# First group's setup rearranged: table loads split, engine orders and banks changed, ten products of zeros put ahead, and two products swapped in each steady period

## The chip, the cores and the metric

One core of a Trainium2 chip runs the kernel. The metric is device time in microseconds (us), the median of three runs. The engines are named as in the profile: PE is TensorE (PEld its weight loads), DVE VectorE, ACT ScalarE, POOL GpSimd and SP the engine that only issues DMAs. ACT issues a few DMAs too, at the start; `ACTq` and `SPq` are those issues.

## What is computed

Four residual steps are applied to `x`, 32 sequences of 128 tokens with 128 features. The first adds an adapter of rank 16 and an embedding, both picked by a language number. The second is attention with 16 heads of 8 features from each token of a side input `s` over the 128 tokens of `x` and over the token itself. The third and fourth are mixtures of feed-forward nets (128 to 512 to 128), with a softmax gate over their outputs.

```python
x = x + _L0_cond_ref(x, language_ids, lora_A, lora_B, lang_embed)   # adapter + embedding
x = x + _L1_cond_ref(x, s, seq_len, Wq, bq, Wk, bk, Wv, bv, Wo, bo, b_prev, b_self)
x = x + _L2_cond_ref(x, type_label, wi, wo, swi, swo, g1, g2)       # 1 expert + 2 shared
x = x + _L3_cond_ref(x, type_idx, ...)                              # 2 experts + 3 shared

# of _L1: one softmax over 128 masked keys and the token's own key
query = seq2 + b_self
key = jnp.concatenate([seq1 + b_prev, seq2 + b_self], 1)
value = jnp.concatenate([seq1, seq2], 1)
score_prev = jnp.einsum('bhqd,bhkd->bhqk', q, k[:, :, :l1]) * SCALE
score_self = (q * k[:, :, l1:]).sum(-1, keepdims=True) * SCALE
```

## The kernel before

The 32 sequences go in 8 groups of 4 (`NB`). A tile of a group is 128 features by 4 sequences by 128 tokens, 512 columns. Every engine runs its own list of steps, and all lists come from one schedule written out by hand: `START` for the first group, whose attention has nothing beside it; `SECOND` for the feed-forward nets of group 0 with the attention of group 1; `STEADY`, six times, for each further period of 32 feed-forward units with the next group's attention laid between them; and `LAST`. An entry such as `a("half", 3)` calls the step `half` on each engine that has one, in the order of the list. An engine works strictly in that order, and waits on semaphores for what other engines give.

The first group's way is this. SP issues the loads of `x`, `lora_a`, `lora_be`, `wraw` (the four attention weights), `s`, and then five small and five large late loads (the shared feed-forward weights). ACT issues `langs`, `lens`, `const` (identity, masks, key numbers), `labels` and `vec` (the biases). On DVE nothing starts until all four tables have landed. Then:

- `lora1`, `lora2`: PE multiplies `lora_a`, DVE keeps each sequence's language in `adapt`, PE multiplies `lora_be`, and DVE adds the sum to `x0`, which gives `x1`. Between the two, DVE turns weights into another order (`natural`: `wn`, `perm`), makes the head masks and the low parts `w_lo` and `s2_lo`.
- `split_x`, `split_s`: a product of full precision is made of three cheaper ones, `hi*hi`, `lo*hi` and `hi*lo` (`hi_passes`, `lo_pass`; lines 623, 624 and 628). ACT rounds to the high part and DVE subtracts for the low part.
- `biases`: five small products and three DVE instructions into `bias`. They write bank 0, from which the self keys are made too.
- `proj`, `proj_v`: the keys of `x1` (bank 3), self keys (bank 0), queries (bank 2) and values; ACT copies each out with its bias. DVE puts the first key in the padded places and multiplies the keys by four head masks (`k_heads`, line 1220).
- `self`: DVE makes `k_self` = q times the self key, PE sums it over each head (line 685), ACT copies it out as `s`.
- `half` 0 to 7: raw scores of sequence `k // 2` in halves (line 711), of which DVE takes maxima (`M`, `m_nat`, line 1237); `pair_exp`, `pair_t`, `pair_max`, `pair_heads` carry the maxima of two sequences to where the exponent needs them.
- `E`, `X`, `AV`: scores again in the other direction minus the maximum (lines 749 and 758), the exponential (`probs`, line 986) and the product with the values (line 775).

ACT's list between is `first_q` (four head masks times `q`), `high_w` 0 and 1 (high parts of shared weights), `pair_exp`. In a steady period the gate of the third step runs among the attention: `hid`, `logit`, `soft`, `mix2` (12 DVE instructions, line 1340) give the tile from which `f1` unit 12 starts (line 825).

Of the kernel before, what the change touches and what calls it, by code (L numbers as in the profile page):

```python
# [112 lines left out]
def heads(step, name):  # L113
# [4 lines left out]
START = [a("load"), a("consts"), a("load_s"), a("lora1"), a("stage"), a("natural"), a("split_s"),  # L118
         a("lora2"), a("split_x"), a("biases"), a("proj"), a("proj_v", 0), a("proj_v", 1), a("self"), p("load"),
         *heads(a, "first_q"),  # L120
         *[a("half", k) for k in range(4)], a("M", 0), a("half", 4), a("M", 1), a("half", 5), a("high_w", 0), a("high_w", 1),
# [8 lines left out]
         p("lora1")]  # L130
# [12 lines left out]
     24.5: [a("rec", 2), a("rec", 3)], 25: [a("att", 1), p("load_s"), p("lora1")], 26: [a("wo")],  # L143
# [12 lines left out]
     11: [a("E_keys", 2), f("hid", 0), a("E_max", 2), a("X", 4), f("logit", 0), a("X", 5), f("soft", 0), a("AV", 0), f("mix2"),  # L156
          a("E", 3), a("X", 6), a("AV", 1)],
     12: [p("load"), a("X", 7), a("fin", 0)], 13: [f("split3")], 14: [a("AV", 2)], 14.5: [a("rec", 0), a("rec", 1)],
     15.5: [a("AV", 3), a("att", 0)], 16.5: [a("fin", 1)], 17: [a("rec", 2)], 17.5: [a("rec", 3)],
     18.5: [a("att", 1), p("load_s"), p("lora1")], 19.5: [a("wo")],   # L160
# [13 lines left out]
def cond_resid_kernel(nc, xT, sT, lens, labels, langs, loraA, loraBe, wqkvo, vecs, shared, experts2,  # L174
# [8 lines left out]
    with ExitStack() as ctx:  # L183
# [108 lines left out]
        lora_in = sem("lora_in")  # L292
        tables_in = sem("tables_in")
# [8 lines left out]
        setup_dve = sem("setup_dve")  # L302
        setup_nat = sem("setup_nat")
        setup_act = sem("setup_act")
# [25 lines left out]
        act_first_q = sem("act_first_q")  # L330
        pe_pair = sem("pe_pair")
# [37 lines left out]

        pool_vpad = sem("pool_vpad")  # L370
# [7 lines left out]
        WEIGHTS = [(lora_be[:], loraBe), (wraw[:], wqkvo)]  # L378
        TABLES = [(ints[:, 2], langs), (ints[:, 0], lens), (const[:], consts), (ints[:, 1], labels)]
# [63 lines left out]
        def value_bank(i, keys_too):  # L443

            if i == 1:
                return bank_v
            return bank_a[3 if keys_too else 1]

# [28 lines left out]
        def _(sp):  # L477
            def constants(i, _):
                sp.dma_start(lora_a[:], loraA).then_inc(lora_in, 16)
                for dst, src in WEIGHTS:  # L480
                    sp.dma_start(dst, src).then_inc(weights_in, 16)
# [72 lines left out]
        def _(pool):  # L554
            nc.gpsimd.memset(vpad[:], 0.0).then_inc(setup_pool, 1)
# [60 lines left out]
            run({"self": self_, "self_sub": self_sub, "self_w": self_w, "att": att,  # L616
# [14 lines left out]
        def _(pe):  # L631

            def biases(i, _):

                pe.wait_ge(setup_nat, 3)
# [13 lines left out]
            def lora2(i, _):  # L649
                if isinstance(i, int) and i == 0:  # L650
                    pe.wait_ge(weights_in, 16 * (len(WEIGHTS) + 1))
# [3 lines left out]
            def proj(i, _):  # L655
                if isinstance(i, int) and i == 0:
                    pe.wait_ge(setup_act, 2)
                    pe.wait_ge(setup_dve, 1)

# [4 lines left out]
                wait(pe, act_s2, i + 1)  # L664
                wait(pe, dve_x2, residuals(i))
                wait(pe, dve_s2_lo, i + 1)
# [4 lines left out]
            def proj_v(i, keys_too):  # L671
# [6 lines left out]
                wait(pe, act_proj, 5 * i + (4 if i == 1 else 1))  # L678
# [4 lines left out]
            def self_(i, _):  # L683
                wait(pe, dve_q, i + 1)
                nc.tensor.matmul(bank_a[0][:], hs[:], flat(k_self), start=True, stop=True).then_inc(pe_self, 1)  # L685
# [778 lines left out]
```

## Time and profile before

| | |
|---|---|
| median of three runs | 671.85 us (671.67 to 672.37) |
| the profiled execution | 673.02 us, of which its span is 671.0 us |
| PE busy | 634.1 us, 95% of the span |
| DVE, ACT, POOL busy | 398.6, 336.5, 135.8 us |
| chain that ended last, by engine | PE 82%, DVE 7%, ACT 7%, issue 2%, DMA 1% |

The span counts from the first to the last instruction of the trace; about 2 us lie around it. A view of the chain goes back from the last instruction to what released it, step by step, so its rows in order of time are the path that set the end. The timeline lists an engine's instructions, with the idle time before each and what ended it in brackets.

### The profile page before, as it was taken

The page shows a single profiled execution, that of the slowest core. Times are in us where ns is not written, and L with a number is a line of the kernel's source. Part 1 is how long each engine was busy: PE and PEld are TensorE (multiplying, and loading weights), DVE is VectorE, ACT ScalarE, POOL GpSimd, SP SyncE. Part 2 cuts the span into 40 slices and gives each one's busy share as a digit, 9 for nine tenths or more (in the row PEclk, how much of TensorE's full clock was granted, in tenths as well). Part 3 has the DMA queues.
Part 4 walks back from the last instruction along what each step waited for, and adds up shares of the span by engine and source line. Part 5 has one row for each costly group of instructions (what it writes and reads, how often), then busy time and mean ns, then how long its engine had stood idle before and what let it go on. Part 6 is the DMA issues. An engine that isn't in the chain of part 4 may idle for free.

```text
span 671.0 us, 12383 instructions
## 1 busy us (share of the span) xinstructions
PE 634.1 (95%) x4620; PEld 473.0 (70%) x4620; DVE 398.6 (59%) x833; ACT 336.5 (50%) x542; POOL 135.8 (20%) x197
## 2 busy tenths in 40 slices
PE   4878979999999999999999999999999999999996
PEld 2436567567587767877587776877687775979795
DVE  4777861876466745666386655566466763652425
ACT  1663447454736375353745456362744547454342
POOL 1111011035102060024300260022500251006000
PEclk9878999999999999999999999999999999999998
DMA  7042216003161031603144040702225030513200
GB/s 270 0 159 94 95 50 199 20 1 127 32 203 66 32 126 54 214 1 125 34 138 130 3 156 6 235 29 73 86 93 175 1 127 17 188 65 127 71 9 16
DMA packets 20002, 61.15 MB, mean 91 GB/s; under 512 B 3236, under 2 KB 3688, under 8 KB 19944
## 3 DMA queue, kind: packets, MB, share of 16 engines
q1 hardware_dynamic: 19224, 60.05, 26.7%
q8 instruction: 37, 0.61, 0.4%
q10 hardware_dynamic: 720, 0.32, 0.2%
q14 instruction: 21, 0.17, 0.1%
HBM read 58.26 MB, written 2.10 MB: 90 GB/s over the span
## 4 chain that ended last, share of the span: by engine, by line
PE 82%; DVE 7%; ACT 7%; issue 2%; DMA 1%; ACTq 0%; POOL 0%; DVEq 0%
PE banks L825 13%; PE banks L858 13%; PE banks L623 12%; PE banks L628 11%; PE banks L624 11%; PE banks L749 4%; PE banks L696 4%; PE banks L775 4%; ACT probs L986 2%; PE banks L880 2%; ACT m_heads L991 2%; DVE m_nat L1237 1%; PE banks L758 1%; ACT h_hi L1044 1%; PE banks L685 1%
## 5 line engine op out<-in xcount | busy, mean ns | idle before, releaser
L1294 DVE SCALAR_TENSOR_TENSOR h_lo<-banks,h_hi 128x512 fp32r<-128x512 f32 x160 | 110.3, 690 | 132.2 <-ACT h_hi L1044 131.9
L1044 ACT ACTIVATE h_hi<-banks 128x512 fp32r<-128x512 f32 x160 | 95.6, 597 | 107.7 <-PE banks L628 103.7
L825 PEld LDWEIGHTS banks<-x,ring 128*128 128x128 f32 x768 | 94.5, 194 | 21.4 <-issue 11.6
L825 PE MATMUL banks<-x,ring 128*128 128x128 f32 x768 | 104.7, 282 | 3.8 <-DVE x L1282 2.3
L858 PE MATMUL banks<-h_ex,ring 128*128 128x128 f32 x768 | 103.6, 278 | 0.0
L858 PEld LDWEIGHTS banks<-h_ex,ring 128*128 128x128 f32 x768 | 94.5, 192 | 6.2 <-ACT h_ex L1041 2.1
L1237 DVE TENSOR_REDUCE m_nat<-banks 128x8 f32<-128x1024 f32 x64 | 76.7, 1218 | 29.2 <-PE banks L696 25.6
L1041 ACT ACTIVATE h_ex<-banks,wab_g 128x512 f32<-128x512 f32 x64 | 44.0, 688 | 77.0 <-PE banks L825 76.9
L986 ACT ACTIVATE probs<-banks 128x1024 f32<-128x1024 f32 x64 | 63.8, 1026 | 31.3 <-PE banks L758 31.3
L623 PE MATMUL banks<-x_hi,sh_hi 128*128 128x512 f32 (+1 forms) x168 | 74.2, 442 | 0.0
L623 PE MATMUL banks<-h_hi,sh_hi 128*128 128x512 f32 x160 | 70.1, 438 | 0.4
L628 PE MATMUL banks<-h_lo,sh_hi 128*128 128x512 f32 x160 | 65.3, 408 | 2.0 <-DVE h_lo L1294 2.0
L628 PE MATMUL banks<-x_lo,sh_hi 128*128 128x512 f32 (+1 forms) x168 | 64.9, 386 | 0.0
L624 PE MATMUL banks<-x_hi,sh_lo 128*128 128x512 f32 (+1 forms) x168 | 64.9, 386 | 0.0
L624 PE MATMUL banks<-h_hi,sh_lo 128*128 128x512 f32 x160 | 62.7, 392 | 0.0
L623 PEld LDWEIGHTS banks<-h_hi,sh_hi 128*128 128x128 f32 x160 | 30.0, 188 | 27.3 <-ACT h_hi L1044 10.9
L749 PE MATMUL banks<-q_heads,keys 32*128 32x512 f32 x256 | 39.4, 678 | 7.4 <-ACT probs L986 7.4
L565 POOL TENSOR_TENSOR vpad<-v_sb,mask_g 128x128 f32<-128x128 f32 x32 | 16.0, 501 | 143.2 <-ACT v_sb L973 143.2
L598 POOL TENSOR_TENSOR kf<-s,k_self 128x256 f32<-128x256 f32 x16 | 11.6, 728 | 162.2 <-DVE k_self L1277 162.2
L1044 ACT ACTIVATE h_ex<-banks 128x512 f32<-128x512 f32 x32 | 19.1, 597 | 49.1 <-PE banks L825 49.1
L1058 ACT ACTIVATE outs<-banks 128x512 f32<-128x512 f32 x54 | 32.2, 596 | 22.6 <-PE banks L628 16.9
L623 PEld LDWEIGHTS banks<-x_hi,sh_hi 128*128 128x128 f32 x168 | 31.7, 189 | 16.4 <-issue 8.9
(173 smaller groups left out, 908.5 us busy)
## 6 DMA issues: line engine op xcount, KB each, us to landing
ring<-experts SPq DMA_DIRECT2D x96, 512.0 KB, 4.1
x<-xT SPq DMA_DIRECT2D x8, 256.0 KB, 2.9
s<-sT SPq DMA_DIRECT2D x8, 256.0 KB, 3.5
out<-x SPq DMA_DIRECT2D x7, 256.0 KB, 2.1
ring<-shared SPq DMA_DIRECT2D x3, 512.0 KB, 5.5
outs<-shared SPq DMA_DIRECT2D x2, 512.0 KB, 7.4
const<-consts ACTq DMA_DIRECT2D x1, 257.5 KB, 4.2
wraw<-wqkvo SPq DMA_DIRECT2D x1, 256.0 KB
```

Of the source, the lines that this page charges most:

```text
L623: nc.tensor.matmul(out_ap, a_hi, b_hi, start=start, stop=False)
L624: nc.tensor.matmul(out_ap, a_lo, b_hi, start=False, stop=False)
L628: return nc.tensor.matmul(out_ap, a_hi, b_lo, start=False, stop=stop)
L749: nc.tensor.matmul(bank_a[g], keys[rows, b], q_heads[rows, :, b, :], start=True, stop=False)
L825: last = nc.tensor.matmul(bank[:, cc * P:cc * P + P], ring[:, n % RING, cc * P:cc * P + P], src, start=True, stop=True)
L858: last = nc.tensor.matmul(bank[:, c * P:c * P + P], ring[:, n % RING, F + cc * P:F + cc * P + P], h_ex[:, u % 2, cc], start=(cc == 0 and o ...
L986: nc.scalar.activation(probs[:, b % 3, two].rearrange("p g j t -> p g (j t)"), bank_s[:, two], ACT.Exp).then_inc(act_exp, 1)
L1041: nc.scalar.activation(dst, bank_h[u % 2], ACT.Relu, scale=wab_g[:, o - SUMMED, c:c + 1]).then_inc(act_unit, 1)
L1044: nc.scalar.activation(dst, bank_h[u % 2], ACT.Relu).then_inc(act_unit, 1)
L1058: nc.scalar.activation(outs[:, TILE[o]].rearrange("p b t -> p (b t)"), out_bank(j, o), ACT.Copy).then_inc(act_out, 1)
L1237: nc.vector.tensor_reduce(m_nat[:, b, heads], scores(i, b)[:, 2 * half:2 * half + 2].rearrange("p g (j t) -> p (g j) t", j=J), AXX, ALU.ma ...
L1294: nc.vector.scalar_tensor_tensor(h_lo[:, u % 2], bank_h[u % 2], 0.0, h_hi[:, u % 2].bitcast(F32), ALU.max, ALU.subtract).then_inc(dve_lo, 1)
```

## The change

Orders and waits of the first group change, in seven ways:

- ACT's loads: `langs`, the last three columns of `const`, `lens`, then `vec`, then the 512 other columns and `labels`. DVE starts after the first three (`EARLY`), and waits for the rest (`TABLES`) before `perm`. The weights, `lora_be` and `vec` get a semaphore each.
- POOL first clears one 128x128 tile of `x3`. PE multiplies that tile by itself seven times ahead of `lora1` and three times behind it (`warm`; ten fp32 products of 128x128 into `bank_o`).
- DVE's order: `x1` comes ahead of the masks, each `w_lo` apart; `pad_key` becomes a step of its own, later; `max_mask` and `half_mask` come behind `k_self`.
- The first group's `s2_lo` moves from DVE to POOL.
- Two of the four `k_heads` move to ACT (`first_k`), behind `q` and ahead of `v_self`.
- The first group's values go through `bank_h` and its self product through `bank_o`, so that PE waits there for no copy. `half` 0 and 1 come ahead of `self`.
- In `STEADY` `AV` 1 comes directly behind `AV` 0, ahead of `E` 3 and `X` 6.

```diff
-START = [a("load"), a("consts"), a("load_s"), a("lora1"), a("stage"), a("natural"), a("split_s"),
-         a("lora2"), a("split_x"), a("biases"), a("proj"), a("proj_v", 0), a("proj_v", 1), a("self"), p("load"),
-         *heads(a, "first_q"),
-         *[a("half", k) for k in range(4)], a("M", 0), a("half", 4), ...
+START = [a("load"), a("consts"), a("load_s"), *[a("warm", k) for k in range(7)], a("lora1"), *[a("warm", k) for k in range(3)],
+         a("stage"), a("natural"), a("lora2"), a("split_s"), a("masks"), a("low_w", 0), a("split_x"), a("ones"), a("biases"),
+         a("low_w", 1), a("pad"), a("proj"), a("first_k"), a("late_masks"), a("proj_v", 0), a("proj_v", 1), p("load"),
+         a("half", 0), a("half", 1), a("self"), *heads(a, "first_q"), a("half", 2), a("half", 3), a("M", 0), a("half", 4), ...
...
-     11: [a("E_keys", 2), f("hid", 0), ..., f("soft", 0), a("AV", 0), f("mix2"),
-          a("E", 3), a("X", 6), a("AV", 1)],
+     11: [a("E_keys", 2), f("hid", 0), ..., f("soft", 0), a("AV", 0), a("AV", 1), f("mix2"),
+          a("E", 3), a("X", 6)],
...
-        WEIGHTS = [(lora_be[:], loraBe), (wraw[:], wqkvo)]
-        TABLES = [(ints[:, 2], langs), (ints[:, 0], lens), (const[:], consts), (ints[:, 1], labels)]
+        EARLY = [(ints[:, 2], langs), (const[:, 4 * P:], consts[:, 4 * P:]), (ints[:, 0], lens)]
+        TABLES = [(const[:, 0:4 * P], consts[:, 0:4 * P]), (ints[:, 1], labels)]
...
         @block.gpsimd
         def _(pool):
+            nc.gpsimd.memset(x3[:, 0], 0.0).then_inc(setup_warm, 1)
             nc.gpsimd.memset(vpad[:], 0.0).then_inc(setup_pool, 1)
...
+            def split_s(i, _):
+                if i == 0:
+                    pool.wait_ge(act_s2, 1)
+                    nc.gpsimd.tensor_tensor(s2_lo[:], s2[:], s2_hi[:].bitcast(F32), ALU.subtract).then_inc(pool_s2_lo, 1)
...
+            def warm(i, _):
+                pe.wait_ge(setup_warm, 1)
+                nc.tensor.matmul(bank_o[:, 0:P], x3[:, 0], x3[:, 0], start=True, stop=True)
...
             def proj(i, _):
-                if isinstance(i, int) and i == 0:
-                    pe.wait_ge(setup_act, 2)
-                    pe.wait_ge(setup_dve, 1)
+                if i == 0:
+                    pe.wait_ge(setup_low, 1)
                 wait(pe, act_x1, i + 1)
...
                 wait(pe, act_s2, i + 1)
+                if i == 0:
+                    pe.wait_ge(setup_dve, 1)
+                    pe.wait_ge(setup_low, 2)
                 wait(pe, dve_x2, residuals(i))
...
                 if k == 0:
                     pe.wait_ge(dve_k_heads, 1)
+                    pe.wait_ge(act_k_heads, J // 2)
+                    pe.wait_ge(act_proj, 3)
+                if k == 2:
+                    pe.wait_ge(act_proj, 4)
+                if k == 3:
+                    pe.wait_ge(act_proj, 5)
                     pe.wait_ge(act_self, 1)
-                    pe.wait_ge(act_proj, 5)
...
+            def first_k(i, _):
+                act.wait_ge(dve_keys, 1)
+                for jj in range(J // 2, J):
+                    nc.scalar.activation(flat(k_heads[:, jj]), flat(keys), ACT.Copy,
+                                         scale=head_mask[:, jj:jj + 1]).then_inc(act_k_heads, 1)
...
             c = Chain(setup_chain)
-            dve.wait_ge(tables_in, 16 * len(TABLES))
+            dve.wait_ge(early_in, 16 * len(EARLY))
...
-                for jj in range(J):
+                for jj in range(J if i else J // 2):
```

PE's list from the first load to the scores of sequences 0 and 1. Before:

```order
L647 MATMUL banks<-x,lora_a 64x512 [waits x_in,lora_in]
L653 MATMUL banks<-adapt,lora_be 128x512 [waits dve_adapt,weights_in]
...
L680 MATMUL banks<-wraw,x 128x128 [waits act_proj]
L680 MATMUL banks<-wraw,x 128x128 x3
L685 MATMUL banks<-k_self,hs 128x512 [waits dve_q]
L711 MATMUL banks<-k_heads,q 128x512 [waits act_proj,act_self,dve_k_heads]
L711 MATMUL banks<-k_heads,q 128x512 x7
```

And now:

```order
L656 MATMUL banks<-x 128x128 [waits setup_warm] x7
L673 MATMUL banks<-x,lora_a 64x512 [waits x_in,lora_in]
L656 MATMUL banks<-x 128x128 [waits setup_warm] x3
L679 MATMUL banks<-adapt,lora_be 128x512 [waits dve_adapt,lora_b_in]
...
L710 MATMUL banks<-wraw,x 128x128 x4
L746 MATMUL banks<-k_heads,q 128x512 [waits act_proj,act_k_heads,dve_k_heads]
L746 MATMUL banks<-k_heads,q 128x512 x3
L715 MATMUL banks<-k_self,hs 128x512 [waits dve_q]
L746 MATMUL banks<-k_heads,q 128x512 [waits act_proj]
```

The zeros stand around the first product, and the first two halves of scores have moved ahead of the self product and of ACT's copy of it.

DVE's list between the masked adapter product and the first keys. Before:

```order
L409 COPY perm<-const 128x128
...
L1090 TENSOR_TENSOR w_lo<-wraw,w_hi 128x128 [waits setup_act]
L1090 TENSOR_TENSOR s_lo<-s,s_hi 128x512 [waits act_s2]
L1199 TENSOR_TENSOR x<-x,banks 128x512 [waits pe_lora]
L1090 TENSOR_TENSOR x_lo<-x,x_hi 128x512 [waits act_x1]
```

And now:

```order
L417 COPY perm<-const 128x128 [waits tables_in]
L1267 TENSOR_TENSOR x<-x,banks 128x512 [waits pe_lora]
L1184 TENSOR_REDUCE e<-const 128x16
L1186 TENSOR_REDUCE head_mask<-e 128x4 [waits setup_chain]
L1187 COPY hs<-e 128x128
L1140 TENSOR_TENSOR w_lo<-wn,w_hi 128x128 [waits setup_act]
L1140 TENSOR_TENSOR x_lo<-x,x_hi 128x512 [waits act_x1]
```

The sum `x1` has moved up to right behind `perm`, and `s_lo` has left the list.

PE's list in a steady period, from the last key scores of sequence 2 to feed-forward unit 12. Before:

```order
L758 MATMUL banks<-m_heads,ones 128x512 x4
L913 MATMUL banks<-weighed,const 128x12 [waits dve_hid]
L775 MATMUL banks<-probs,vpad 32x128 [waits dve_mt,pool_vpad,act_exp]
L775 MATMUL banks<-probs,vpad 32x128 x15
L749 MATMUL banks<-q_heads,keys 128x512 [waits act_exp]
L749 MATMUL banks<-q_heads,keys 128x512 x3
L758 MATMUL banks<-m_heads,ones 128x512 x4
L775 MATMUL banks<-probs,vpad 32x128 [waits pool_vpad,act_exp]
L775 MATMUL banks<-probs,vpad 32x128 x15
L825 MATMUL banks<-x,ring 128x128 [waits dve_lo,ring_in4,act_unit,dve_term]
```

And now:

```order
L948 MATMUL banks<-weighed,const 128x12 [waits dve_hid]
L810 MATMUL banks<-probs,vpad 32x128 [waits dve_mt,pool_vpad,act_exp]
L810 MATMUL banks<-probs,vpad 32x128 x15
L810 MATMUL banks<-probs,vpad 32x128 [waits pool_vpad,act_exp]
L810 MATMUL banks<-probs,vpad 32x128 x15
L784 MATMUL banks<-q_heads,keys 128x512 [waits act_exp]
L784 MATMUL banks<-q_heads,keys 128x512 x3
L793 MATMUL banks<-m_heads,ones 128x512 x4
L860 MATMUL banks<-x,ring 128x128 [waits dve_lo,ring_in4,act_unit,dve_term]
```

The second value product has gone ahead of the last scores, and unit 12 now stands directly behind those scores.

## Rows read from the trace of the kernel before

**Rows 1.** Chain that ended last, 0 to 60 us: start us, us, what.

```profile
2.13 5.09 DMA ints<-labels
...
12.71 0.61 DVE x L1199
...
13.34 0.64 ACT x_hi L925
...
15.06 0.76 PE banks L623
...
18.80 1.67 DVE k_heads L1220 x4
...
22.99 1.14 PE banks L711 x8
...
29.96 2.69 PE banks L711 x8
```

**Rows 2.** DMA issues of the first 20 us: KB each, us from issue to landing.

```profile
ints<-lens ACTq DMA_DIRECT2D x1, 16.0 KB, 2.7
ints<-labels ACTq DMA_DIRECT2D x1, 16.0 KB, 5.1
```

**Rows 3.** Timeline, 0 to 30 us: start us, us, engine, line, operation, xcount.

```profile
0.74 1.80 POOL L555 MEMSET vpad<- 128x2048 f32 x1 [0.29 <-POOLq L1453]
...
4.19 1.97 PE L647 MATMUL banks<-x,lora_a 128*64 128x512 f32 x2 [4.19 <-DMA lora_a<-loraA]
...
16.05 0.63 PE L628 MATMUL banks<-x_lo,w_hi 128*128 128x512 f32 x1
...
19.23 0.69 ACT L965 ACTIVATE q<-banks,bias 128x512 f32<-128x512 f32 x1 [0.55 <-PE banks L628]
19.26 0.39 PE L624 MATMUL banks<-s_hi,w_lo 128*128 128x512 f32 x1
...
19.73 1.05 PE L680 MATMUL banks<-wraw,x 128*128 128x128 f32 x8
```

**Rows 4.** Timeline, 30 to 65 us: the same kinds of work in the second group.

```profile
53.32 3.58 PE L825 MATMUL banks<-x,ring 128*128 128x128 f32 x16 [2.27 <-DVE x L1282]
...
58.59 1.71 POOL L602 TENSOR_TENSOR x_lo<-x,x_hi 128x512 fp32r<-128x512 f32 x1 [2.85 <-ACT x_hi L925]
59.09 1.76 DVE L1189 TENSOR_TENSOR pad_key<-const,len_g 128x512 uint8<-128x512 f32 x1
...
59.26 1.09 PE L653 MATMUL banks<-adapt,lora_be 68*128 68x512 f32 x2
```

**Rows 5.** Timeline, 0 to 30 us: ACT's list up to `pair_exp`.

```profile
22.29 0.60 ACT L978 ACTIVATE s<-banks 128x512 f32<-128x512 f32 x1 [0.88 <-PE banks L685]
22.79 2.55 ACT L1002 ACTIVATE q_heads<-q,head_mask 128x512 f32<-128x512 f32 x4
...
25.24 1.99 ACT L925 ACTIVATE sh_hi<-ring 128x1024 fp32r<-128x1024 f32 x2
...
28.80 0.42 ACT L1009 ACTIVATE m_exp<-m_nat 128x256 f32<-128x256 f32 x1 [1.58 <-DVE m_nat L1237]
```

**Rows 6.** Stretches: us, busy us by engine (PE first), granted clock, DMA share, GB/s.

```profile
30.00:31.00 1.00, 1.00 (x6) 0.85 (x8) 1.00 (x2) 0.54 (x2) 0.00 (x0) 0.50 0.00 0
...
42.00:44.00 2.00, 2.00 (x28) 0.87 (x32) 1.79 (x9) 1.71 (x5) 0.50 (x1) 0.78 0.96 336
```

**Rows 7.** PE's waits, 140 to 620 us: us in total, times, longest.

```profile
PE banks L749 <- ACT probs L986: 4.3, 6, 0.7
```

**Rows 8.** Timeline, 172 to 192 us: a steady period.

```profile
180.18 1.14 PE L749 MATMUL banks<-q_heads,keys 32*128 32x512 f32 x8 [0.71 <-ACT probs L986]
...
181.48 1.08 PE L775 MATMUL banks<-probs,vpad 128*32 128x128 f32 x32
...
182.49 2.05 PE L825 MATMUL banks<-x,ring 128*128 128x128 f32 x16
```

**Rows 9.** Timeline, 182 to 182.6 us: four of the twelve `mix2` instructions.

```profile
181.74 1.13 DVE L1340 SCALAR_TENSOR_TENSOR x<-outs,gate,x 128x128 f32<-128x128 f32 x4
```

More of the change, by code:

```diff
@@ L129 @@
          a("first_wo", 0), a("f1", 0), a("f1", 1), a("rec", 2), a("rec", 3), a("att", 1), p("load_s"), a("first_wo", 1),
-         p("lora1")]
+         p("lora1"), p("pad")]
 SECOND = among_units(join(
@@ L677, in proj_v @@
                     return
-                wait(pe, act_proj, 5 * i + (4 if i == 1 else 1))
+                if i != 0:
+                    wait(pe, act_proj, 5 * i + (4 if i == 1 else 1))
                 for b in range(NB):
@@ L684, in self_ @@
                 wait(pe, dve_q, i + 1)
-                nc.tensor.matmul(bank_a[0][:], hs[:], flat(k_self), start=True, stop=True).then_inc(pe_self, 1)
+                nc.tensor.matmul(self_bank(i), hs[:], flat(k_self), start=True, stop=True).then_inc(pe_self, 1)
             def S(i, b):
@@ L915, in logit @@
                                  start=True, stop=True).then_inc(pe_logit, 1)
-            run({"biases": biases, "lora1": lora1, "lora2": lora2, "proj": proj, "proj_v": proj_v, "self": self_, "S": S, "half": half, "mt": mt_, "pair_t": pair_t, "E": E, "E_keys": E_keys, "E_max": E_max,
+            run({"warm": warm, "biases": biases, "lora1": lora1, "lora2": lora2, "proj": proj, "proj_v": proj_v, "self": self_, "S": S, "half": half, "mt": mt_, "pair_t": pair_t, "E": E, "E_keys": E_keys, "E_max": E_max,
                  "AV": AV, "wo": wo, "first_wo": first_wo, "f1": f1, "f2": f2, "hid": hid_, "tok_h": tok_h, "tok_o": tok_o,
@@ L976, in self_ @@
                 wait(act, pe_self, i + 1)
-                wait(act, dve_s2_lo, i + 1)
-                nc.scalar.activation(flat(s_self), bank_a[0][:], ACT.Copy).then_inc(act_self, 1)
+                if i == 0:
+                    act.wait_ge(pool_s2_lo, 1)
+                wait(act, dve_s2_lo, i)
+                nc.scalar.activation(flat(s_self), self_bank(i), ACT.Copy).then_inc(act_self, 1)
             def X(i, k):
@@ L1148, in weights @@
                 dve.wait_ge(late_in, 16 * len(LATE_CONSTS))
+                c(nc.vector.tensor_copy(labels_f[:], ints[:, 1]))
                 c(nc.vector.tensor_reduce(gv_s[:], gv[:], AXX, ALU.max))
@@ L1383, in mix_bank @@
                                                    ALU.mult, ALU.add).then_inc(done, 1)
-            run({"natural": natural_, "biases": biases, "lora1": lora1, "split_s": split_s, "lora2": lora2, "split_x": split_x, "proj": proj, "q_heads": q_heads_, "M": M, "mt": mt_, "pair_max": pair_max,
+            run({"natural": natural_, "low_w": low_w, "masks": masks, "late_masks": late_masks, "pad": pad, "biases": biases, "lora1": lora1, "split_s": split_s, "lora2": lora2, "split_x": split_x, "proj": proj, "q_heads": q_heads_, "M": M, "mt": mt_, "pair_max": pair_max,
                  "fin": fin, "rec": rec, "wo": wo, "first_wo": first_wo,
```

84 lines of the change are left out of this document (57 added, 27 removed).

## The prediction

> **What bounds the kernel now.** PE is busy for 95% of the span, and from about 53 us on the chain that ended last is almost all PE work: feed-forward products with the next group's attention between them. What is cut from the time before that point, all later work moves up by; what is cut behind it counts only where PE stands idle. I read the views in this order. First the chain of the first 60 us [rows 1]: there PE is not the bound. The chain starts with a load that DVE waits for, the `labels`, which land at 7.2 us; then it runs through DVE's setup list to the sum `x1` at 12.71, over ACT's rounding to the first key product at 15.06, over DVE's `k_heads` at 18.80 and the self product to the first scores at 22.99, and on to ACT's `pair_exp` at 28.80 [rows 5]. Second, the granted clock and the durations together. The clock column is low in the 30s and comes back inside 42 to 44 [rows 6]. At the start it says full, but the products there say otherwise: two of the same shape take 0.63 us at 16.05 and 0.39 at 19.26 [rows 3], so PE ran at 1.2 GHz until about 18.8 and at 2.4 after. Third, the waits of the steady periods: in each of six, PE stands 0.71 us ahead of the last scores of a group, until ACT is done with an exponential [rows 7, 8].
>
> **The start of DVE's work.** It now hangs on the third of ACT's issues instead of the fourth, and no large load lies ahead of it. The third slot is at 1.65 us (the fourth was at 2.13, and they are 0.48 apart), and `lens` landed 2.7 after its issue [rows 2]: 4.35, where it was 7.2. So the adapter product `lora1` takes over as the bound. It starts at 4.19 as before if the seven products of zeros are through. Each is two passes over 128 columns. A pass of that width took 3.58/16 = 0.22 us at 1.2 GHz [rows 4] and 1.05/8 = 0.13 at 2.4 [rows 3]. Clearing the tile takes about 0.2 (2048 columns took 1.80 [rows 3], so 128 take little more than the start of such an instruction), and fourteen passes from 0.95 end at 4.0: nothing is lost. `lora1` ends at 6.16 at the low clock, some 0.4 earlier if PE speeds up within it. The masked product follows on DVE (as long as `x1`, about 0.65), to 6.8 at most, then `lora2`, 1.09 at 2.4 GHz [rows 4], to 7.9 or a bit before. The three further products of zeros take 0.8 at 2.4 GHz and hide behind DVE.
>
> **The sum `x1`.** It stands behind `perm` on DVE, and `perm` now waits for the two table loads that are issued last. The sixth slot is at 3.10. With the time that `labels` took, 5.1 [rows 2], they land at 8.2; with that of `lens` it would be 5.8, and then `lora2` decides. I take 8.2, as `labels` is that same load behind that same big one. `perm` adds 0.2, so `x1` starts at 8.4 where it was 12.71: 4.3 us won.
>
> **From `x1` to the first key product.** `x1` 0.61 and ACT's rounding 0.64 [rows 1] bring us to 9.7. The product also needs `w_lo`, which DVE makes behind the masks, at about 9.5. Here a moved step bites. POOL makes `s2_lo` from about 8.4, when ACT has rounded `s`, and POOL took 1.71 for that shape. In the same stretch a DVE instruction with two inputs in SBUF took 1.76 [rows 4], where `x1`, of the same size, takes 0.61 [rows 1]: it stood until POOL was done. `w_lo` and `x_lo` are such instructions. So `w_lo` comes at 9.7 to 10.3, not at 9.7, and I take the product at 10.0, where it was 15.06: 5.06 won. The bounds of this step are 0 and 0.6 us lost. The Trainium skill has this as a rule: SBUF — State Buffer, "Who interferes with whom", says that a VectorE instruction with two SBUF inputs and a GpSimd instruction that reads SBUF exclude each other for a whole instruction, and that the order of issue decides who stands. By that rule, with POOL first, the loss would be the upper bound; rows 4 agree with it.
>
> **From there to the first scores.** Before it took 22.99 - 15.06 = 7.93 us. Now the third key product waits for `x_lo`, and the keys are copied out at 12.0. Self keys and queries need the biases and the other `w_lo`, at 11.4 on DVE; six products at 2.4 GHz start 0.23 apart, and ACT has copied `q` (0.69 [rows 3]) at 13.7. DVE pads the keys in 1.3 as before, makes two `k_heads` at 0.42 (1.67/4 [rows 1]) until 14.1, then `k_self` until 14.7. ACT makes the other two at 2.55/4 = 0.64 each [rows 5], until 15.0. Both values' copies and the self product are no longer ahead. `half` 0 starts at 15.1 instead of 22.99: 7.9 won. Of it 0.4 to 0.5 is the four `k_heads` shared out, about 2 the self product with its copy, about 1.2 the products at the high clock.
>
> **What is late next.** Not all of it arrives, since ACT becomes the bound. In the trace of before ACT was done with `high_w` at 27.23 and waited 1.58 for maxima [rows 5]. Now ACT's list goes on from `half` 0 and 1 (1.14 [rows 1]) at 16.2, over the self product to its copy at 17.35, where it was 22.29; `first_q` and both `high_w` follow without a gap, 4.94 us from the copy's start [rows 5], to 22.3. DVE has its four maxima by 20.9. So `pair_exp` starts at 22.35 instead of 28.80, and **6.45 us** are won, not 7.9. The later steps up to 53 us hang on `pair_exp`, in unchanged orders, and move with it, as do the expert loads.
>
> **The clock behind it.** In the trace of before the level falls at 29.2, after PE was nearly idle, and is back at 42.9, after it was busy with scores and value products [rows 6]. Now PE has an idle stretch of about 3 us ahead of `pair_t`, so I expect the same low level over the same work, and nothing won or lost. This is my weakest step.
>
> **The swap.** It looks like 6 x 0.71 = 4.3 us. But what follows is unit 12, which reads the tile that `mix2` makes. Its fifth instruction gives the first piece: of the four shown [rows 9], each 0.35 long and so spaced (1.13 - 0.35)/3 = 0.26, it is the second, from 182.00 to 182.35. PE started unit 12 at 182.49 [rows 8]. `mix2` hangs on ACT's exponentials and the gate, which don't move. So PE, at unit 12 some 0.7 earlier, waits until 182.40: 0.09 us per period, **0.5 us** for six. The bounds are 0 and 4.3. ACT gets its last scores 0.3 later (a value product of 1.08 ahead, less the 0.71 idle), and had a full microsecond free there. `pad_key` as a step of its own adds a wait that is already met; `labels_f` moves off the path, at nothing. POOL's list gets one step ahead of `vpad`, whose input is not there before 15 us.
>
> **The sum.** The profiled execution took 673.02, with a span of 671.0; less 6.45 and 0.5 that is a span of 664.05 and 666.07 in all. The median lies 1.17 below the profiled execution, so 671.85 - 6.95 = **664.9 us**.
>
> **The rivals.** (1) A late setup. If the products of zeros don't lift the clock in time, the three behind `lora1` take 1.3 and end at 7.5, `lora2` takes twice 1.09, and `x1` starts at 9.6 instead of 8.4; if the low level holds through the key products, they cost another 1.2. With POOL's bound of 0.3 more, 1.1 to 2.7 are lost: 666.0 to 667.6, typically 666.2. For it speaks that only such a long busy stretch (15 to 18.8 us) lifted the clock in rows 3, and that no row shows products of zeros. Against it speaks that PE is busy from 1 to 6 us now. The Trainium skill, TensorE: Matmul & The Clock Gate, "What's actually happening", has the low level as the state at rest and activity as what releases it; by it zeros should do as well as data, and the forecast stands. (2) The clock stays high after the idle stretch, since what lies ahead of it is denser than before. Then the scores that took 2.69 [rows 1] take half, 1.35 saved, and the exponent's scores up to 43 us save about 2 more: 3.4 together, 661.5. (3) The swap brings its whole 4.3, if `mix2` moves up too: 661.1. Nothing in rows 8 and 9 shows a reason. (4) The start's gain is given back: a shared weight or a load is late, PE stands again ahead of 53 us, and the time is within 0.2%. The late loads are through by 16 us, so little speaks for it. (5) Slower: the level falls already before the first scores, since PE has short gaps there, and stays low until the second group. It costs 1.14 + 1.1 for scores and self product, 2 x 2.3 for two sequences of scores and values (180.18 to 182.49 [rows 8]), and 1.5 at the first units (3.58 against 2.05 [rows 4, 8]): 8.3, so 673.2. It decides from 7.0 us of extra PE time on the path. The work at 23 to 27 us ran at the full level in the trace of before, which speaks against it.
>
> **How the numbers follow.** The forecast 0.55 (its own range 663.9 to 666.0); rival 1 0.20; rival 2 0.12; rival 3 0.06; rival 4 0.04; rival 5 0.03. The range of 661.4 to 667.6 takes in rivals 1 and 2 with the bounds of `w_lo` and the tables. Faster by over 0.2%, about what a measurement of this kernel can tell from no change, is all but rivals 4 and 5: 0.93; within it 0.04; slower 0.03.
>
> **What would show it.** Right: `x1` at 8.0 to 8.8, products 0.40 us long from the first key product on, `half` 0 near 15.1, ACT without a gap from the self copy to `pair_exp` at 22.3, a PE wait of some 0.6 on `mix2` in place of that on the exponential. Wrong: `lora1` later than 4.2 (the zeros cost time), key products of 0.63, `pair_exp` waiting for maxima, the granted clock at 1.00 through the 20s and 30s, or steady periods shorter by more than 0.2.

## The result and the profile after

| | before | after |
|---|---|---|
| median | 671.98 us (671.67 to 672.37, 4 runs) | 666.25 us (665.96 to 667.29, 4 runs) |
| the profiled execution, its span | 673.02, 671.0 | 667.29, 665.4 |
| start of `pair_exp` | 28.80 [rows 5] | 23.82 |
| start of the first feed-forward unit | 53.32 [rows 4] | 48.32 |

The changed kernel takes 0.9917 of the time (0.9900 to 0.9934). It wins 5.7 us, where 6.95 were forecast, and 664.9 was 1.35 too low. The spans differ by 5.6: 5.0 before the first unit, and some 0.5 in six steady periods (0.09 each, below).

The page of the changed kernel, its first lines and the clock row:

```profile
span 665.4 us, 12430 instructions
...
PE 635.5 (95%) x4640; PEld 475.8 (72%) x4640; DVE 398.0 (60%) x830; ACT 337.6 (51%) x544; POOL 137.5 (21%) x199
...
PEclk8789999999999999999999999999999999999999
```

The chain that ended last, 0 to 60 us, of the changed kernel (start us, us, what):

```profile
3.10 5.34 DMA ints<-labels
8.73 0.69 DVE x L1267
9.83 0.74 DVE hs L1187
10.83 0.80 PE banks L643
...
16.75 1.14 PE banks L746 x8
...
18.98 0.60 ACT s L1028
19.58 2.44 ACT q_heads L1052 x4
22.02 1.89 ACT sh_hi L960 x2
...
48.32 3.58 PE banks L860 x16
```

It is the chain of [rows 1] with `x1` 3.98 us earlier, the key product 4.23, `half` 0 6.24 and the first unit 5.00. From the self copy at 18.98 to `pair_exp` it is ACT's list alone.

The timeline of the changed kernel up to 24 us (start us, us, engine, line, operation, in brackets the idle time and what ended it):

```profile
1.00 3.36 PE L656 MATMUL banks<-x 128*128 128x128 f32 x14 [1.00 <-POOL x L569]
...
4.29 1.97 PE L673 MATMUL banks<-x,lora_a 128*64 128x512 f32 x2
...
5.32 0.18 DVE L1157 CAST langs_f<-ints 128x32 f32<-128x32 int32 x1 [5.32 <-DMA ints<-lens]
...
6.19 1.39 PE L656 MATMUL banks<-x 128*128 128x128 f32 x6
...
7.60 1.10 PE L679 MATMUL banks<-adapt,lora_be 68*128 68x512 f32 x2
...
8.46 0.28 DVE L417 COPY perm<-const 128x128 f32<-128x128 f32 x1 [0.65 <-DMA ints<-labels]
...
9.22 1.27 POOL L603 TENSOR_TENSOR s_lo<-s,s_hi 128x512 fp32r<-128x512 f32 x1 [6.53 <-ACT s_hi L960]
...
9.75 0.82 DVE L1187 COPY hs<-e 128x128 f32<-128x128 f32 x1
...
10.50 0.28 DVE L1140 TENSOR_TENSOR w_lo<-wn,w_hi 128x128 fp32r<-128x128 f32 x1
...
11.42 0.63 PE L644 MATMUL banks<-x_hi,w_lo 128*128 128x512 f32 x1
...
14.08 0.39 PE L644 MATMUL banks<-s_hi,w_lo 128*128 128x512 f32 x1
...
23.82 0.40 ACT L1059 ACTIVATE m_exp<-m_nat 128x256 f32<-128x256 f32 x1
```

Four things are to be seen. DVE starts when `lens` is there, 5.32, and `perm` when `labels` is, 8.46. The three products of zeros behind `lora1` take 1.39 us and end at 7.58, just ahead of `lora2`, so most of them ran at the low level. POOL's subtraction starts at 9.22 and ends at 10.49, and the DVE copy `hs`, begun at 9.75, ends at 10.57. And products of one shape take 0.63 us at 11.42 and 0.39 at 14.08: the level of the clock fell once more, after it had been at its high level for `lora2` (1.10, as in [rows 4]). `pair_exp` shows no idle time ahead of it, where [rows 5] had 1.58.

The stretches of the changed kernel (us, busy us by engine, granted clock, DMA share, GB/s), beside [rows 6]:

```profile
8.00:10.00 2.00, 1.81 (x12) 1.15 (x10) 1.51 (x5) 1.62 (x6) 0.78 (x1) 1.00 0.95 335
10.00:12.00 2.00, 1.30 (x5) 0.87 (x4) 2.00 (x9) 0.28 (x2) 0.49 (x1) 0.65 1.03 420
...
14.00:16.00 2.00, 2.00 (x13) 1.74 (x13) 1.97 (x6) 1.90 (x4) 0.00 (x0) 1.00 0.91 365
24.00:26.00 2.00, 1.73 (x8) 1.26 (x10) 1.00 (x2) 0.76 (x3) 0.00 (x0) 0.56 0.00 0
...
36.00:38.00 2.00, 2.00 (x28) 0.92 (x20) 1.83 (x7) 2.00 (x6) 0.78 (x1) 0.53 0.93 309
...
48.00:50.00 2.00, 1.68 (x8) 1.68 (x9) 1.94 (x3) 0.00 (x0) 0.00 (x0) 0.53 0.00 0
```

PE runs at 1.2 GHz from the start to about 7 (by the durations of `lora1` and of the zeros behind it), from about 10.6 to 14, from 24.2 to 37.9 and from 48.1 to 51.5. The last two are those of before, 5 us earlier; the stretch from 10.6 is new.

PE's waits of the changed kernel, 140 to 620 us, and its timeline at the first full steady period:

```profile
PE banks L860 <- DVE x L1410: 4.6, 6, 0.8
```

```profile
173.35 1.95 PE L810 MATMUL banks<-probs,vpad 128*32 128x128 f32 x64
...
177.37 2.05 PE L860 MATMUL banks<-x,ring 128*128 128x128 f32 x16 [0.77 <-DVE x L1410]
```

The wait of [rows 7] is gone, and another of nearly the same length (0.77 us instead of 0.71) stands in its place. Unit 12 starts at 182.49 and 569.41 before, at 177.37 and 563.86 now: over five periods 0.43 us are won, 0.09 each.

### The profile page after: what moved, and what is told of

Read it like the earlier page. It is cut to its first block, busy times and chain, and to the rows that moved or that the text cites. A ratio compares the mean times of both kernels' runs of the same rounds, so it can differ in the third digit from the quotient of the medians.

```text
span 665.4 us, 12430 instructions
## 1 busy us (share of the span) xinstructions
PE 635.5 (95%) x4640; PEld 475.8 (72%) x4640; DVE 398.0 (60%) x830; ACT 337.6 (51%) x544; POOL 137.5 (21%) x199
## 4 chain that ended last, share of the span: by engine, by line
PE 81%; DVE 7%; ACT 7%; issue 3%; DMA 1%; ACTq 0%; POOL 0%; DVEq 0%
PE banks L860 14%; PE banks L893 13%; PE banks L643 13%; PE banks L648 12%; PE banks L644 11%; PE banks L726 4%; PE banks L784 3%; PE banks L810 3%; ACT probs L1036 2%; PE banks L915 2%; ACT m_heads L1041 2%; DVE x L1410 1%; ACT h_hi L1094 1%; PE banks L715 1%; PE banks L793 1%
```

## The experiments

All are edits of the changed kernel. One kernel's executions lie 1 to 4 us apart on these chips, so I read each edit first at its own place in the trace, and then at the median, against the kernel before on the same chip. `a1_changed_again` is the changed kernel once more; it serves as the yardstick.

| run | ratio to before | `x1` | key product | `half` 0 | `pair_exp` | first unit |
|---|---|---|---|---|---|---|
| changed kernel | 0.9917 | 8.73 | 10.83 | 16.75 | 23.82 | 48.32 |
| a1_changed_again | 0.9909 (0.9881 to 0.9937) | 8.72 | 10.74 | 17.09 | 24.15 | 47.05 |
| e2_no_zeros | 0.9940 (0.9920 to 0.9959) | 9.90 | 11.65 | 17.40 | 24.47 | 48.98 |
| e3_zeros_mid | 0.9925 (0.9901 to 0.9949) | 8.52 | 10.53 | 15.66 | 22.73 | 47.02 |
| e4_s_lo_dve | 0.9931 (0.9906 to 0.9956) | 8.64 | 10.14 | 17.35 | 24.42 | 47.89 |
| e5_high_late | 0.9919 (0.9894 to 0.9944) | 8.70 | 10.36 | 16.69 | 22.51 | 46.10 |
| e6_no_swap | 0.9912 (0.9886 to 0.9937) | 8.75 | 10.54 | 16.70 | 23.77 | 47.24 |
| e7_zeros_high | 0.9880 (0.9855 to 0.9906) | 8.75 | 12.04 | 18.28 | 24.09 | 47.64 |
| e8_all_tables | one run, 672.42 us | 12.96 | 14.71 | 20.40 | 27.47 | 51.94 |
| e9_fill_scores | 0.9881 (0.9861 to 0.9901) | 8.76 | 10.85 | 16.78 | 23.85 | 46.31 |
| e10_fill_units | 0.9912 (0.9895 to 0.9929) | 8.79 | 10.55 | 17.17 | 24.24 | 47.72 |
| e11_all_fills | 0.9862 (0.9841 to 0.9882) | 8.79 | 12.08 | 18.26 | 24.08 | 46.15 |
| e12_k_heads_dve | 0.9913 (0.9891 to 0.9935) | 8.87 | 10.70 | 17.57 | 24.64 | 48.15 |

**e8: DVE waits for all tables first.**

```diff
             dve.wait_ge(early_in, 16 * len(EARLY))
+            dve.wait_ge(tables_in, 16 * len(TABLES))
```

> The changed kernel, but VectorE waits for all tables before its first instruction, as in the kernel before. Theory (the split loads are worth the time from 5.3 to 8.4 us of VectorE's list, less what perm waits anyway): VectorE starts at 8.4, the masked product ends at 10.6, x1 starts at 11.9 instead of 8.73, and pair_exp comes 3 us later, near 27. Rival (the split is worth little, as perm waits for the last table in any case): x1 within 1 us of 8.73.

DVE's list of that run:

```profile
8.61 0.18 DVE L1158 CAST langs_f<-ints 128x32 f32<-128x32 int32 x1 [8.61 <-DMA ints<-labels]
...
12.96 0.69 DVE L1268 TENSOR_TENSOR x<-x,banks 128x512 f32<-128x512 f32 x1 [1.68 <-PE banks L679]
```

`x1` is 4.2 us later and `pair_exp` 3.65. Of the 4.2, 3.3 are DVE's later start. The rest, which was not expected (`x1` was to start at 11.9), is the clock: `lora2` came 4.8 us after the last product of zeros and took 2.05 us instead of 1.10. The difference shrinks on the way, since `hs` finds POOL done and takes 0.22. The split loads are the largest piece of the change that a run undoes, though this is a single execution.

**e2: no products of zeros.**

```diff
-a("load_s"), *[a("warm", k) for k in range(7)], a("lora1"), *[a("warm", k) for k in range(3)],
+a("load_s"), a("lora1"),
```

> The changed kernel without its ten products of zeros. Theory (the zeros buy little, as the clock falls again before the key products): adapter product lora2 at 1.2 GHz takes about 2.0 us instead of 1.10 and the five bias products follow later, so the sum x1 starts at 9.6 instead of 8.73; the key products run at 1.2 GHz as they do anyway; the scores start at about 17.6 instead of 16.75, and the time is 0.6 to 1.0 us above the changed kernel's 666.25. Rival (the zeros carry the start's gain): the clock stays low until after the scores, half 0 starts later than 18.3 and the time is over 667.5.

The adapter product of that run, against 1.10 in the changed kernel:

```profile
7.82 2.04 PE L679 MATMUL banks<-adapt,lora_be 68*128 68x512 f32 x2 [1.86 <-DVE adapt L1249]
```

`x1` is 1.17 later, the key product 0.82, `pair_exp` 0.65. Of the 1.17, 0.94 is the longer `lora2`, and 0.2 is that DVE started later in this execution (5.54). So the ten products lift the clock for `lora2`, as forecast. What they are worth at `pair_exp` is less clear: 0.65 against the first trace of the changed kernel, 0.3 against its second (a1). The intervals of the medians meet.

**e4: `s_lo` back on DVE, behind the last `w_lo`.**

```diff
-                    nc.gpsimd.tensor_tensor(s2_lo[:], s2[:], s2_hi[:].bitcast(F32), ALU.subtract).then_inc(pool_s2_lo, 1)
...
                 low(w_lo[:, 2], wraw[:, 2], w_hi[:, 2]).then_inc(setup_low, 1)
+                dve.wait_ge(act_s2, 1)
+                low(s2_lo[:], s2[:], s2_hi[:]).then_inc(pool_s2_lo, 1)
```

> The changed kernel with the low part of s back on VectorE, behind the last w_lo, so GpSimd has nothing to do beside VectorE's masks. Theory (the GpSimd subtraction blocked VectorE): the copy hs takes 0.23 instead of 0.82, the first w_lo starts at 9.95 instead of 10.50 and the first key product at 10.3 instead of 10.83; s_lo costs VectorE 0.6 after 11.2, ahead of pad_key, so the self-key products start at about 12.3 as now, and the gain at the scores is 0 to 0.4. Rival: hs is slow by itself (0.82 again) and nothing moves but VectorE's list grows by 0.6.

The timeline of that run:

```profile
9.65 0.22 DVE L1187 COPY hs<-e 128x128 f32<-128x128 f32 x1
...
10.14 0.78 PE L641 MATMUL banks<-x_hi,w_hi 128*128 128x512 f32 x1
...
12.12 0.77 PE L641 MATMUL banks<-s_hi,w_hi 128*128 128x512 f32 x1 [0.35 <-DVE s_lo L1138]
```

`hs` takes 0.22 where it took 0.82: POOL's subtraction was what DVE stood for. The ten traces in which the two overlap agree: there `hs` takes 0.40 to 0.83 us and ends 0.07 to 0.09 us after POOL's subtraction each time. The first key product comes 0.69 earlier, 0.60 of it from `hs` and 0.09 from an earlier `x1`. At `half` 0 nothing is left of it, but the net of this edit can't be read there: the products of `s` now wait for `s_lo`, and in this execution the low level held from 9.8 to 16.6, where it was over at 14 in the changed kernel's first trace.

**e3: three products of zeros behind the biases.**

```diff
-a("ones"), a("biases"),
+a("ones"), a("biases"), *[a("warm", k) for k in range(3)],
```

> The changed kernel with three more products of zeros between the bias products and the first key product, where TensorE sat idle from 10.1 to 10.8 us and its clock fell at 10.6. Theory (the idle stretch and the one-column bias products let the clock fall): the key products take 0.40 instead of 0.63, ACT copies q at 13.9 instead of 14.74, the scores start at 15.9 instead of 16.75, time about 665.5. Rival (the fall has another cause, or zeros don't count): key products still 0.63 until about 14, scores at 16.7 or later, time 666.3.

The timeline of that run:

```profile
9.86 0.92 PE L656 MATMUL banks<-x 128*128 128x128 f32 x6
...
10.85 0.40 PE L644 MATMUL banks<-x_hi,w_lo 128*128 128x512 f32 x1
...
15.66 1.14 PE L746 MATMUL banks<-k_heads,q 32*128 32x512 f32 x8 [0.46 <-issue]
```

Here every key product ran at 2.4 GHz, and from the first of them to `half` 0 it is 5.13 us, against 5.1 in the prediction's working and 5.92 in the changed kernel. So 0.8 of what was missing at `half` 0 was the low level. That the three products of zeros held the level up is not shown: in e7 and e11, below, it had fallen ahead of the same three. `pair_exp` came 1.09 earlier, but the first unit ran at the low level (3.78 us), which lasted from 46.4 to 53.2, and the median didn't move.

**e5: both `high_w` of ACT behind `pair_heads`.**

```diff
-a("M", 1), a("half", 5), a("high_w", 0), a("high_w", 1),
+a("M", 1), a("half", 5),
...
-a("M", 5), *[a("pair_heads", jj) for jj in range(J)], a("E", 0),
+a("M", 5), *[a("pair_heads", jj) for jj in range(J)], a("high_w", 0), a("high_w", 1), a("E", 0),
```

> The changed kernel with both high_w steps of ScalarE behind pair_heads, where it waits 2.67 us for scores. Theory (ScalarE's list of first_q and high_w sets pair_exp): pair_exp starts at 22.5, when VectorE has its four maxima, instead of 23.82, everything behind moves with it, and the time is about 665.0, 1.2 to 1.3 below the changed kernel. Rival (maxima or something else sets it): pair_exp within 0.2 of 23.8 and the time as before, 666.25.

ACT's list of that run:

```profile
18.93 0.60 ACT L1028 ACTIVATE s<-banks 128x512 f32<-128x512 f32 x1 [1.36 <-PE banks L715]
...
22.51 0.42 ACT L1059 ACTIVATE m_exp<-m_nat 128x256 f32<-128x256 f32 x1 [0.54 <-DVE m_nat L1307]
```

With the self copy at the same place, `pair_exp` comes 1.31 earlier and waits for maxima instead. ACT's list was the bound, by 1.3 us, and DVE's maxima are next, as the prediction had it. The median shows none of it (0.9919, where 665.0 us were expected and 665.98 came).

**a1 and e7: the changed kernel again, and e3 with e5.**

> The changed kernel again, unchanged. Theory (the order of events up to ACT's pair_exp is fixed, and what differs between executions is where TensorE's clock changes level): self copy, pair_exp and first scores in the same distances from each other as in its first trace, but the clock falls and rises at other places, and the times of its executions spread by 1 to 3 us. Rival (the trace seen is the only one there is): the level falls at 10.6 and 24.2 us again within 0.1, and the executions agree within 0.5 us.

> Two edits of the changed kernel together: three more products of zeros ahead of the key products, and both high_w steps behind pair_heads. Theory (ScalarE's list and the clock of the key products are separate costs and add up): scores at 15.7, pair_exp at 21.5, set by VectorE's maxima, 2.3 us ahead of the changed kernel, and a median of about 664.2. Rival (they hide each other): pair_exp at 22.5 or later, median 665.3 or more.

`lora1` in the changed kernel's second trace, and a few of its stretches (us, busy by engine, clock, DMA share, GB/s):

```profile
4.28 1.22 PE L673 MATMUL banks<-x,lora_a 128*64 128x512 f32 x2
```

```profile
28.00:30.00 2.00, 1.26 (x12) 0.43 (x4) 2.00 (x3) 0.69 (x1) 0.00 (x0) 0.88 0.03 8
...
32.00:34.00 2.00, 2.00 (x17) 0.60 (x14) 0.25 (x3) 0.90 (x2) 0.00 (x0) 0.50 0.70 215
...
80.00:82.00 2.00, 2.00 (x9) 0.50 (x6) 1.62 (x9) 0.36 (x2) 0.00 (x0) 0.50 0.00 0
```

It is the same program, and the level changes at other places: it was up within `lora1`, fell at 11.4 instead of 10.6 and at 25.1 instead of 24.2, was back at 28.5, fell again at 31.9, was high for the first unit (2.05 us instead of 3.58) and low around 80, where the first trace showed 1.00. From the self copy to `pair_exp` it is 4.83 us, as in the first trace. Its six executions took 665.03 us at a mean granted clock of 0.990 up to 668.59 at 0.979; eleven of the kernel before, beside it, 671.20 at 0.991 up to 675.42 at 0.981. The longer executions are, with few exceptions, those with the lower clock. So most of the spread is probably the clock's; no run separates it from other causes.

PE's timeline of e7 at the inserted zeros:

```profile
10.77 1.63 PE L656 MATMUL banks<-x 128*128 128x128 f32 x6
```

The level had fallen by 9.4, before they came. They took 1.63 us instead of the 0.92 in e3 and held the key product back to 12.04, so `pair_exp` missed the 21.5 expected. From `half` 0 to `pair_exp` it took 5.81 instead of 7.07: e5's gain is there. The median, 665.38, is 1.7 us below that of a1, with overlapping intervals, and not at the 664.2 expected.

**e6: the two products in the steady periods swapped back.**

```diff
-a("AV", 0), a("AV", 1), f("mix2"),
-          a("E", 3), a("X", 6)],
+a("AV", 0), f("mix2"),
+          a("E", 3), a("X", 6), a("AV", 1)],
```

> The changed kernel with the two products in the steady periods in their old order. Theory (unit 12 waits for mix2 in either order): the wait of 0.71 us ahead of the last scores is back, the wait of 0.77 ahead of unit 12 is gone, a steady period takes 77.38 us instead of 77.30, in all 0.5 us longer. Rival (the swap is worth its whole wait): periods of 78.0, in all 4.3 us longer.

PE's timeline of that run in the same period:

```profile
173.22 1.14 PE L784 MATMUL banks<-q_heads,keys 32*128 32x512 f32 x8 [0.71 <-ACT probs L1036]
...
175.53 2.05 PE L860 MATMUL banks<-x,ring 128*128 128x128 f32 x16
```

The old wait is back, the one on `mix2` is gone, and unit 12 starts at 175.53, 252.93, 330.33: a period is 77.40 long, against 77.30. The swap is worth 0.1 per period, as expected, and not its whole wait. The medians can't show that.

**e9: products of zeros in the idle stretches of the scores** (nine ahead of `pair_t`, six behind the first `E`, into banks that nothing else holds there).

```diff
-a("pair_exp", 0), a("pair_t", 0),
+a("pair_exp", 0), *9 * [a("fill", 0)], a("pair_t", 0),
...
-a("E", 0), a("X", 0), a("M", 7),
+a("E", 0), *6 * [a("fill", 1)], a("X", 0), a("M", 7),
```

> The changed kernel with nine more products of zeros in TensorE's idle stretch ahead of pair_t and six between the first E and the second. Theory (the low level over the first group's scores and exponentials costs PE time on the path, and the idle stretch ahead is what lets it fall): granted clock 1.00 from 22 to 36 us, the two halves take 1.2 instead of 2.7, first feed-forward product at 45.0 instead of 48.32, time 2 to 3.4 us below the changed kernel of the same chip. Rival (the level falls all the same, or ACT sets that stretch): clock 0.50 again over E, and a time within 0.7 us of the changed kernel or above it.

Stretches and PE's timeline of that run:

```profile
24.00:26.00 2.00, 1.70 (x10) 0.83 (x10) 1.22 (x2) 1.01 (x3) 0.00 (x0) 1.00 0.00 0
```

```profile
24.67 1.80 PE L754 MATMUL banks<-k_heads,q 32*128 32x512 f32 x8
...
37.72 1.94 PE L792 MATMUL banks<-q_heads,keys 32*128 32x512 f32 x8 [1.02 <-ACT probs L1044]
```

Up to `pair_exp` this execution is the changed kernel's own (23.85 against 23.82). Then the level stays high to 37.9, the scores take 1.80 us instead of 2.75, and the first unit starts at 46.31 instead of 48.32. It missed the 45.0 expected: the level fell at 37.9 all the same and was back at 41.3. That the zeros held it is well supported: in all twelve traces without zeros in these stretches, the kernel before among them, the level falls between 22.5 and 29.2 us, and in e9 and e11 (below) alone it doesn't. The ratio is 0.9881, against 0.9909 and 0.9917, with intervals that meet.

**e10: eight products of zeros ahead of the first units.**

```diff
-a("first_wo", 0), a("f1", 0),
+a("first_wo", 0), *8 * [a("fill", 2)], a("f1", 0),
```

> The changed kernel with eight more products of zeros in TensorE's idle stretch ahead of the first feed-forward products. Theory (the low level there costs 1 us, after which VectorE's reciprocals and POOL's product set the end): the first sixteen passes take 2.05 instead of 3.58, and the second output product follows 2.5 instead of 3.4 us after the first feed-forward product; time about 1.0 below the changed kernel. Rival: the level falls all the same, 3.58 again, same time.

PE's timeline of that run:

```profile
47.72 2.05 PE L868 MATMUL banks<-x,ring 128*128 128x128 f32 x16 [0.29 <-DVE x L1360]
```

The unit takes 2.05, but it did so in a1 without zeros too. The median shows nothing (0.9912). In the other traces without these zeros the unit ran at either level, with 2.05 to 2.50 us of idle time ahead of it each time, so this run can't say what the zeros did.

**e11: all of it together** (e5's order, three products of zeros behind the biases, five ahead of `pair_t`, five behind the first `E`, eight ahead of the first units).

> Both high_w steps behind pair_heads, three products of zeros ahead of the key products, five ahead of pair_t, five behind the first E and eight ahead of the first units. Theory (the low levels and ScalarE's list are the rest of the first group's cost): pair_exp at 21.5 to 22.5, high clock throughout, first unit at 43.5 to 44.5, median about 661.5 to 662.5. Rival (they don't add up, since ACT's exponentials and the reciprocals are next): no better than the kernel with zeros and high_w moved alone, 665.4.

Stretches of that run:

```profile
16.00:18.00 2.00, 1.82 (x12) 1.43 (x10) 1.70 (x6) 1.75 (x3) 0.00 (x0) 0.99 0.00 0
...
60.00:100.00 40.00, 35.91 (x230) 26.02 (x234) 25.21 (x44) 20.40 (x33) 5.91 (x14) 1.00 0.30 96
```

663.72 us (663.21 to 664.23), ratio 0.9862: 9.0 below the kernel before on that chip, and its executions lie only 1.0 apart. From 16.0 us on the level stayed high until the last microseconds of the execution. The start went as in e7: the level had fallen at 9.2, the three zeros behind the biases took 1.63, and `pair_exp` came at 24.08, not at the expected 21.5 to 22.5; the first unit at 46.15 instead of 44.5. Whether these three are better left out wasn't tried.

**e12: all four `k_heads` on DVE.**

```diff
-                for jj in range(J if i else J // 2):
+                for jj in range(J):
```

> The changed kernel with all four k_heads on VectorE again and none on ScalarE. Theory (ScalarE's two end 1.6 after q and set the scores): VectorE has its four at 16.3, the scores start at 16.4 instead of 16.75, but k_self ends at 16.9 instead of 16.1, still before the first two halves are done, so the self copy and pair_exp come 0.3 earlier: the sharing bought nothing. Rival (sharing pays): scores and pair_exp 0.2 or more later than in the changed kernel.

The timeline of that run:

```profile
14.47 1.68 DVE L1290 TENSOR_SCALAR k_heads<-keys,head_mask 128x512 f32<-128x512 f32 x4
...
16.14 1.50 PE L710 MATMUL banks<-wraw,x 128*128 128x128 f32 x8
...
17.57 1.14 PE L746 MATMUL banks<-k_heads,q 32*128 32x512 f32 x8
```

DVE was done at 16.15, but in this execution PE ran at 1.2 GHz until 17 and was itself the bound of `half` 0. Its time from the key product to `half` 0, 6.9 us, can't be set against a1's 6.35, whose products were faster from 14.9 on. So what the sharing brings is not settled; the ratio, 0.9913, shows no difference. In the changed kernel's first trace ACT's two ended at 16.65 and `half` 0 followed at 16.75, after 0.46 us of idle time of PE; four on DVE from 14.60, at the 1.68 us of this run, would have ended at 16.28. By this estimate the sharing won nothing there.

## Why the prediction was right, and where it was off

Point by point, with the first trace of the changed kernel:

- **DVE's start** was forecast at 4.35 and is 5.32. `lens` took 3.6 us to land, not 2.7. The masked product ended at 7.45 instead of 6.8, and `lora2` started at 7.60. Hidden all the same, but barely: `labels` landed at 8.44, forecast 8.2, `perm` ended at 8.74, `lora2` at 8.70, and `x1` started at 8.73 instead of 8.4. Here 0.3 was lost.
- **Products of zeros**: `lora2` takes 1.10. Right, and e2 shows the mechanism. But the seven ahead of `lora1` took 3.36 us, not 3.1, and `lora1` starts at 4.29, past the 4.2 that the prediction named as a sign of being wrong. It cost nothing, as `lora1` ended at 6.26 and DVE came to its product at 6.77. The three behind it took 1.39, not 0.8: they ended at 7.58, as rival 1 had it, 0.1 after the masked product.
- **The key product** was forecast at 10.0 and is 10.83. The block by POOL was foreseen, but taken at 0.3 with 0.6 as the bound; it cost 0.60 (e4), the whole bound. Another 0.2 was lost without POOL: from `x1` to the product it is 1.50 in e4, where the prediction has 1.3 without a block. The instruction that stood was the copy `hs`, not `w_lo`: it has one input, so the reason given, two inputs in SBUF, is not the one that acted. That DVE would stand was right, the term was too small. The Trainium skill, SBUF — State Buffer, "Who interferes with whom", names copies too among the VectorE instructions that can contend with GpSimd, when their operands meet its conditions; 0.82 against 0.22 us agrees.
- **From there to `half` 0**, 5.1 was forecast and 5.92 measured. The step that failed is the premise that all key products run at 2.4 GHz. The level was up for `lora2` and fell again at 10.6, after PE had had only the five thin products of the biases and a wait of 0.70. Products of 0.63 us were a sign of being wrong in the prediction, and it came. That was the second half of rival 1, and e3 gives its price: 0.8. In the same step the prediction puts 0.4 to 0.5 down to the four `k_heads` shared out. By its own numbers four on DVE would have been done by 15.0, as ACT's two are, and e12 doesn't show a gain either.
- **ACT as the bound**: forecast 4.94 from the self copy to its end and no wait, measured 4.84 and none. Right, and e5 shows that it held 1.3 us. The list started late, though: the self copy was forecast at 17.35 and is at 18.98. It also took `half` 0's gain of 6.24 down to 4.98 at `pair_exp`.
- **Behind it**: the same low levels over the same work in the profiled execution, and 5.00 at the first unit. The weakest step held in that trace, but a1 shows that it is not a property of the kernel: there the first unit started 1.27 earlier with `pair_exp` 0.33 later. That it held in the trace compared is luck. e9 gives the price of rival 2, which is the level staying high there: 2.0 us at the first unit, not 3.4, with the level low again from 37.9 to 41.3.
- **The swap**: 0.09 a period forecast, 0.09 measured. Right, by the row of `mix2`, and e6 undoes it alone. Rival 3's 4.3 us are not there.

The sum: 6.45 + 0.5 forecast, 5.0 + 0.5 in the spans. The 1.5 missing at `pair_exp` are 0.3 (`x1`), 0.3 (POOL's block beyond what was taken), 0.2 (the same stretch without the block) and 0.8 (the clock), less 0.1 on ACT's list. The measured 666.25 lies in rival 1's 666.0 to 667.6, nearly at its typical 666.2. It was right in its second half, the low level over the key products. In its first half the three zeros did end at 7.58, but `lora2` ran at the high level and `x1` was not at 9.6. So the forecast's path was right and its clock wrong, and rival 1's number is in part luck.

No run undoes the moved self product and the changed banks alone. That they took about 2 us off the path is read from the chains: before, self product, wait and copy lay between `k_self` and `half` 0 (21.13 to 22.99), and now they come behind it.

## What to carry to other kernels

A step that moves work to another engine should be checked against what is in flight beside its new place: POOL's subtraction took up to 0.60 us from DVE, nearly the 0.69 that it spared DVE. Where PE waits in a start phase, the level of its clock is part of the sum: products of zeros in its idle stretches brought the first unit 2.0 us forward (e9, 7.7 us below the kernel before, against the changed kernel's 5.7 and a1's 6.2), more than most reorderings. With ACT's order of e5 and further zeros the time is 9.0 below (e11). But ahead of a product that is due they take 1.63 us at the low level and hold it back by 1.2 to 1.3. And a wait that is removed has to be followed to what the next instruction needs: 0.71 us of wait became 0.09 of gain.

## What the runs showed of the hardware that was not expected

- **The level of TensorE's clock changes at other moments in other executions of one program.** With the same seven products of zeros ahead, `lora1` took 1.97 us in one execution of the changed kernel and 1.22 in the other, so the first rise differed by more than 1 us. The first fall came between 9.2 and 12.4 us in the traces that start with these zeros, ahead of the key products or among them, and in e3 at 22.5. The Trainium skill, TensorE: Matmul & The Clock Gate, "What's actually happening", says that the change of level is not tied to the start of the kernel and differs from run to run; these traces agree. Executions of one kernel lie 3.6 and 4.2 us apart here (665.03 to 668.59, and 671.20 to 675.42), the longer ones mostly at the lower mean clock. That is several times what most of the edits move.
- **The granted clock of a stretch can read 1.00 while products run at 1.2 GHz**, until the first change of level: before, products of 0.63 us at 16.05 [rows 3] under a full column, and in the changed kernel `lora1` with 1.97 at 4.29. Durations have to be read beside it.
- **The copy `hs`, with one input in SBUF, stood for POOL's subtraction**, as the instruction with two does in [rows 4]: it took 0.22 us without overlap and 0.82 with it, and ended 0.08 us after POOL.
- **The time of a small load differs between executions of one order.** `lens`, 16 KB, the third of ACT's loads in the changed kernel and all its edits, landed 2.7 (e8) to 3.9 us (e2) after its issue; before, as the second, it was 2.7. So its place in the order is not shown to be the cause of the 3.6 that the forecast missed. Several loads count on one semaphore here, so the landing of a single one is inferred.
